# First M product half by half, q of block 0 pulled forward, and a last addition that alternates between row tiles

## What was changed

The first M product of block 0 goes through the two contraction halves e in turn: for each e all three products (high-high, low-high, high-low), where before all high-high products of both halves stood first. M of block 1 is no longer made right behind it but after q of block 0, so q(0,0) follows M of block 0 at once, m_hi part first and m_lo part second. M of pair 1 now comes before q(0,1), in the ring as well. M products of later pairs claim their two ring banks one by one and finish one bank before the other. The first x tiles are loaded, and cut, ahead of the second block of Wk; eight warm-up products instead of ten (two more behind the first Wk piece, as before). VectorE's and ScalarE's programs follow this order, and make_bias(2) stands two steps later. At the end, head 0 of both row tiles is added before head 1 of both, TensorE fills in that order, both tiles' statistics follow, and there is one square root and one reciprocal for both tiles.

```diff
--- before.py
+++ after.py
@@ -126,7 +126,7 @@
     BY_DVE = ITEMS - CP
     BY_POOL_TILES = 2 * BY_DVE
     STEPS = 2 * CP
-    WARM_UPS = 10
+    WARM_UPS = 8
 
 
     wk_pieces = [(0, slice(0, 1), slice(e, e + 1)) for e in range(T)] + [(0, slice(1, 2), slice(0, T))]
@@ -134,7 +134,7 @@
 
 
     def fill_numbers():
-        order = [("m", 0, 0), ("q", 0, 0), ("q", 0, 1), ("m", 1, 0), ("m", 2, 0)]
+        order = [("m", 0, 0), ("q", 0, 0), ("m", 1, 0), ("q", 0, 1), ("m", 2, 0)]
         order += [("q", 1, 0), ("m", 3, 0), ("s", 0, 0), ("q", 1, 1), ("s", 0, 1)]
         for r in range(2, CP + 1):
             order += [("q", r, 0), ("s", r - 1, 0), ("q", r, 1), ("s", r - 1, 1)]
@@ -225,7 +225,7 @@
         return ps[:, 2 * s + h, 0:d]
 
     def last_y_no(s, h):
-        return 2 * LAST + 2 * s + h
+        return 2 * LAST + 2 * h + s
 
     block = ctx.enter_context(nc.Block())
 
@@ -261,9 +261,9 @@
 
         load_wk(0)
         load_wk(1)
-        load_wk(2)
         for e in range(T):
             load_first_xt(e)
+        load_wk(2)
         load_wk(3)
         load_wk(4)
         load_wk(5)
@@ -308,54 +308,49 @@
             for _ in range(WARM_UPS):
                 pe.matmul(ps_m[:, 0:P], ident[:, :], ident[:, :], start=True, stop=True)
             pe.wait_ge(wk_in[0], 16)
-            for _ in range(WARM_UPS // 5):
+            for _ in range(WARM_UPS // 4):
                 pe.matmul(ps_m[:, 0:P], ident[:, :], ident[:, :], start=True, stop=True)
+
+        def m_product(c, blocks, out, a, b, e, t, **kw):
+            return pe.matmul(out.rearrange("p (k e) -> p k e", k=2)[:, blocks],
+                             (wq_hi, wq_lo)[a][:, e, t * P:(t + 1) * P], (wk_hi, wk_lo)[b][c % 2][:, blocks, e, :], **kw)
+
+        def stage_first_m(k):
+
+            blocks = slice(k, k + 1)
+            for e in range(T):
+                landed = T + 1 if k else e + 1
+                for a, b in ((0, 0), (1, 0), (0, 1)):
+                    pe.wait_ge((wq_hi_ready, wq_lo_ready)[a], e + 1)
+                    pe.wait_ge((wk_hi_ready, wk_lo_ready)[b], landed)
+                    for t in range(T):
+                        done = m_product(0, blocks, first_m(k)[:, t, :], a, b, e, t,
+                                         start=a == b == e == 0, stop=b == 1 and e == T - 1)
+            done.then_inc(second_filled if k else filled, 1)
 
         def stage_m(c):
             f = fill("m", c)
-            claim(f, 1)
-            for blocks in (slice(0, 1), slice(1, 2)) if c == 0 else (slice(0, 2),):
-
-                def landed(e):
-
-                    return next(n + 1 for n, (pair, part, es) in enumerate(wk_pieces)
-                                if pair == c and part == blocks and es.start <= e < es.stop)
-
-                def m_of(t):
-
-                    bank = ps_o[:, t, :] if blocks == slice(1, 2) else half_of(f, t)
-                    return bank.rearrange("p (k e) -> p k e", k=2)[:, blocks]
-
-                def product(t, a, b, e, **kw):
-                    return pe.matmul(m_of(t), (wq_hi, wq_lo)[a][:, e, t * P:(t + 1) * P],
-                                     (wk_hi, wk_lo)[b][c % 2][:, blocks, e, :], **kw)
-
+            claim(f, 0)
+            for at, t in enumerate(halves_of(f)):
+                if at:
+                    claim(f, 1)
+                for a, b in ((0, 0), (1, 0), (0, 1)):
+                    pe.wait_ge((wk_hi_ready, wk_lo_ready)[b], c + T + 1)
+                    for e in range(T):
+                        done = m_product(c, slice(0, 2), half_of(f, t), a, b, e, t,
+                                         start=a == b == e == 0, stop=b == 1 and e == T - 1)
+            done.then_inc(filled, 1)
+
+        def stage_first_q_high():
+
+            f = fill("q", 0, 0)
+            pe.wait_ge(block_hi_ready, 1)
+            for a in range(2):
+                if a:
+                    pe.wait_ge(evicted, fill("m", 0) + 1)
                 for e in range(T):
-                    pe.wait_ge(wq_hi_ready, e + 1)
-                    pe.wait_ge(wk_hi_ready, landed(e))
-                    for t in range(T):
-                        product(t, 0, 0, e, start=e == 0, stop=False)
-                for e in range(T):
-                    pe.wait_ge(wq_lo_ready, e + 1)
-                    for t in range(T):
-                        product(t, 1, 0, e, start=False, stop=False)
-                for e in range(T):
-                    pe.wait_ge(wk_lo_ready, landed(e))
-                    for t in range(T):
-                        done = product(t, 0, 1, e, start=False, stop=e == T - 1)
-                if blocks == slice(1, 2):
-                    done.then_inc(second_filled, 1)
-                else:
-                    done.then_inc(filled, 1)
-
-        def stage_first_q_high():
-
-            f = fill("q", 0, 0)
-            pe.wait_ge(evicted, fill("m", 0) + 1)
-            for e in range(T):
-                pe.wait_ge(first_xt_hi, e + 1)
-                for t in halves_of(f):
-                    for a in range(2):
+                    pe.wait_ge(first_xt_hi, e + 1)
+                    for t in halves_of(f):
                         pe.matmul(half_of(f, t), (m_hi, m_lo)[a][:, 0, e, t * P:(t + 1) * P],
                                   xt_cut(0, 0)[:, e, :], start=a == e == 0, stop=False)
 
@@ -563,32 +558,34 @@
             pe.wait_ge(wo_lo_ready, H)
             pe.wait_ge(evicted, fill("z", ITEMS - 1, 1) + 1)
             pe.wait_ge(o_hi_ready, LAST + 1)
-            for s in range(ST):
-                for h in range(2):
+            for h in range(2):
+                for s in range(ST):
                     for b in range(2):
                         last_y_product(s, h, 0, 0, b, start=b == 0, stop=False)
-            pe.wait_ge(o_lo_ready, LAST + 1)
+                if h == 0:
+                    pe.wait_ge(o_lo_ready, LAST + 1)
+                    for s in range(ST):
+                        last_y_product(s, h, 0, 1, 0, start=False, stop=False)
+            pe.wait_ge(o_hi_ready, LAST + 2)
             for s in range(ST):
-                for h in range(2):
-                    last_y_product(s, h, 0, 1, 0, start=False, stop=False)
-            pe.wait_ge(o_hi_ready, LAST + 2)
-            for h in range(2):
                 for b in range(2):
-                    last_y_product(0, h, 1, 0, b, start=False, stop=False)
+                    last_y_product(s, 0, 1, 0, b, start=False, stop=False)
             pe.wait_ge(o_lo_ready, LAST + 2)
-            for h in range(2):
-                last_y_product(0, h, 1, 1, 0, start=False, stop=True).then_inc(y_ps, 1)
-            for h in range(2):
+            for s in range(ST):
+                last_y_product(s, 0, 1, 1, 0, start=False, stop=True).then_inc(y_ps, 1)
+            for s in range(ST):
+                last_y_product(s, 1, 0, 1, 0, start=False, stop=False)
                 for b in range(2):
-                    last_y_product(1, h, 1, 0, b, start=False, stop=False)
-                last_y_product(1, h, 1, 1, 0, start=False, stop=True).then_inc(y_ps, 1)
+                    last_y_product(s, 1, 1, 0, b, start=False, stop=False)
+                last_y_product(s, 1, 1, 1, 0, start=False, stop=True).then_inc(y_ps, 1)
 
         warm_up()
-        stage_m(0)
+        stage_first_m(0)
         stage_first_q_high()
         stage_q_low(0, 0)
+        stage_first_m(1)
+        stage_m(1)
         stage_q(0, 1)
-        stage_m(1)
         stage_m(2)
         stage_q(1, 0)
         stage_m(3)
@@ -815,16 +812,16 @@
         cut_wq(0)
         cut_wk(1)
         cut_wq(1)
+        cut_first_xt(0)
+        cut_first_m(0)
+        cut_first_xt(1)
         cut_wk(2)
-        cut_first_m(0)
-        for e in range(T):
-            cut_first_xt(e)
-        cut_first_m(1)
         cut_wk(3)
         cut_q(0, 0)
+        cut_first_m(1)
         cut_wk(4)
+        cut_m(1)
         cut_q(0, 1)
-        cut_m(1)
         cut_wk(5)
         cut_m(2)
         cut_q(1, 0)
@@ -920,9 +917,8 @@
         cut_wo(LAST, 1)
         for t in range(T):
             cut_last_o(t)
-        for s in range(ST):
-            act.wait_ge(moments_ready, s + 1)
-            act.activation(std[:, s:s + 1], moments[:, s, 1:2], ACT.Sqrt, bias=eps[:, :]).then_inc(std_ready, 1)
+        act.wait_ge(moments_ready, ST)
+        act.activation(std[:, :], moments[:, :, 1], ACT.Sqrt, bias=eps[:, :]).then_inc(std_ready, 1)
 
     @block.gpsimd
     def _(pool):
@@ -1219,22 +1215,24 @@
         def add_last(s, h):
             dve.wait_ge(y_ps, last_y_no(s, h) + 1)
             dve.wait_ge(weight_ready, LAST + 1)
-            dve.wait_ge(y_added, 2 * ST * LAST + (2 * s + 1 if h else 0))
+            dve.wait_ge(y_added, 2 * ST * LAST + (s + 1 if h else 0))
             dve.scalar_tensor_tensor(acc[:, s, :], y_last(s, h), weight[:, h, s:s + 1],
                                      acc[:, s, :], ALU.mult, ALU.add).then_inc(y_added, 1)
 
         def normalise():
```

(22 more changed lines are left out.)

## The computation

```python
def L0(x, adj, Wq, Wk, Wv, Wout):      # n = 2048, d = 256, h = 8 heads
    q = (x @ Wq).reshape(h, n, d)
    k = (x @ Wk).reshape(h, n, d)
    v = (x @ Wv).reshape(h, n, d)
    a = einsum('hnd,hmd->hnm', q, k) * d ** -0.5 + adj + adj
    a = where(adj == 0.0, -1000000.0, a)
    a = softmax(a, axis=-1)
    a = where(adj == 0.0, 0.0, a)
    out = einsum('hnm,hmd->hnd', a, v).transpose(1, 0, 2).reshape(n, h * d)
    return out @ Wout
out = layernorm(x + L0(x, adj, Wq, Wk, Wv, Wout), axis=-1, eps=1e-5)
```

## Baseline

| | |
|---|---|
| median of 3 executions | 400.91 us (400.37 to 401.13) |
| profiled execution, its own time | 399.48 us |
| its span, slowest core (all cores 396.2 to 397.8) | 397.8 us |
| PE busy | 387.5 us (97%) |
| DVE busy | 261.2 us (66%) |
| ACT busy | 167.7 us (42%) |
| POOL busy | 187.2 us (47%) |
| granted TensorE clock, mean by core | 0.995 to 0.998 |
| PE busy in 0 to 2, 7 to 8, 10 to 12 us | 0.10, 0.41, 1.69 us |
| PE busy in 391.4 to 398 us | 0.00 us |

### Profiler output for the unedited kernel

One profiled execution on the slowest core, in us unless ns is written; L12 is line 12 of the kernel. 1 busy time (PEld: TensorE's weight loads), 2 busy tenths in 40 slices (PEclk: granted clock), 3 DMA queues, 4 the chain that ended last, 5 costly groups with the idle time before them and its releaser, 6 DMA issues.

```text
span 397.8 us, 5795 instructions; the slowest of 8 cores (396.2 to 397.8 us)
## 1 busy us (share of the span) xinstructions
PE 387.5 (97%) x1784; PEld 321.1 (81%) x1784; DVE 261.2 (66%) x304; ACT 167.7 (42%) x201; POOL 187.2 (47%) x115
## 2 busy tenths in 40 slices
PE   7999999999999999999999999999999999999993
PEld 6777888888888888888888888888888888878883
DVE  1778977789657485664647296753738576988634
ACT  3643431364433427244251726416160715575521
POOL 0378843459544518365361807537180802357210
PEclk9999999999999999999999999999999999999999
DMA  7992000010000001200000001200000000001000
GB/s 183 328 307 81 2 0 2 0 53 2 1 2 0 0 2 54 81 1 28 0 0 2 0 2 55 75 5 26 2 0 0 2 0 2 26 2 26 0 2 26
DMA packets 5212, 13.73 MB, mean 35 GB/s; under 512 B 576, under 2 KB 1344, under 8 KB 5184
## 3 DMA queue, kind: packets, MB, share of 16 engines
q1 hardware_dynamic: 4896, 13.11, 10.3%
q10 hardware_dynamic: 288, 0.26, 0.4%
HBM read 13.11 MB, written 0.26 MB: 34 GB/s over the span
## 4 chain that ended last, share of the span: by engine, by line
PE 92%; DVE 2%; issue 2%; ACT 2%; DMA 2%; DVEq 0%; ACTq 0%
PE ps_o L455 22%; PE ps_ring L400 21%; PE ps_ring L426 21%; PE ps_ring L378 14%; PE ps_ring L390 7%; PE ps_ring L330 3%; DMA wo_raw<-wq_t 2%; PE ps_o L545 2%; PE ps_misc L540 1%; PE ps_ring L545 1%; PE ps_ring L359 1%; ACT logits L776 1%; PE ps_misc L518 0%; PE ps_misc L511 0%; DVE acc L1223 0%
## 5 line engine op out<-in xcount | busy, mean ns | idle before, releaser
L978 POOL TENSOR_TENSOR logits<-logits,maxes 128x1024 f32<-128x1024 f32 x23 | 55.0, 2407 | 91.0 <-DVE keymax L1124 59.9
L793 ACT ACTIVATE z_hi<-ps_ring 128x1024 fp32r<-128x1024 f32 (+1 forms) x35 | 29.2, 854 | 105.7 <-PE ps_ring L426 105.6
L1094 DVE TENSOR_TENSOR qk_lo<-ps_ring,qk_hi 128x1024 fp32r<-128x1024 f32 (+1 forms) x34 | 34.6, 1034 | 51.6 <-ACT qk_hi L751 51.6
L1161 DVE TENSOR_TENSOR z_lo<-ps_ring,z_hi 128x1024 fp32r<-128x1024 f32 (+1 forms) x35 | 34.7, 1007 | 22.8 <-ACT z_hi L793 22.7
L1110 DVE TENSOR_TENSOR logits<-ps_ring,bias 128x1024 f32<-128x1024 f32 (+1 forms) x39 | 39.5, 1027 | 12.8 <-PE ps_ring L400 11.6
L1153 DVE TENSOR_TENSOR p_lo<-logits,p_hi 128x1024 fp32r<-128x1024 f32 x32 | 43.0, 1366 | 4.0 <-ACT p_hi L782 3.9
L751 ACT ACTIVATE qk_hi<-ps_ring 128x1024 fp32r<-128x1024 f32 (+1 forms) x34 | 29.0, 870 | 36.4 <-PE ps_ring L390 36.3
L426 PE MATMUL ps_ring<-p_hi,xa_hi 128*128 128x512 f32 x128 | 40.0, 394 | 0.2
L426 PE MATMUL ps_ring<-p_hi,xa_lo 128*128 128x512 f32 x128 | 39.5, 390 | 0.0
L1124 DVE TENSOR_TENSOR keymax<-keymax,logits 128x512 f32<-128x512 f32 x48 | 34.1, 711 | 6.4 <-DVE logits L1110 3.8
L776 ACT ACTIVATE logits<-logits 128x1024 f32<-128x1024 f32 x32 | 33.8, 1056 | 10.7 <-DVE logits L1148 8.5
(11 more groups left out here) (177 smaller groups left out, 718.7 us busy)
## 6 DMA issues: line engine op xcount, KB each, us to landing
bias<-adj_t SPq DMA_DIRECT2D x4, 512.0 KB, 11.9
wo_raw<-wout SPq DMA_DIRECT2D x8, 256.0 KB, 3.0
logits<-wv SPq DMA_DIRECT2D x4, 512.0 KB, 11.0
staging<-x_n SPq DMA_DIRECT2D x4, 512.0 KB, 3.4
logits<-wk_t SPq DMA_DIRECT2D x3, 512.0 KB, 9.3
staging<-x_t SPq DMA_DIRECT2D x3, 512.0 KB, 3.3
staging<-x_t SPq DMA_DIRECT2D x2, 256.0 KB, 6.9
logits<-wk_t SPq DMA_DIRECT2D x2, 128.0 KB, 5.6
```

Source lines behind the costliest of these rows:

```text
L978: pool.tensor_tensor(tile, tile, maxes[h][:, :].unsqueeze(1).to_broadcast([P, WIDE // R, R]), ALU.subtract).then_inc(shifted, 1)
L1094: done = dve.tensor_tensor(lo, ps[:, banks, :].rearrange("p t (h r) -> p t h r", h=2), hi, ALU.subtract)
L1161: done = dve.tensor_tensor(lo, ps[:, banks, :].rearrange("p t (k r) -> p t k r", k=2), hi, ALU.subtract)
```

## Timing with the edit

Slower: a run takes 1.2% more time than it did.

The changed kernel takes 405.83 us against 400.32 us before, medians of six executions each: ratio 1.0124 (95% interval 1.0103 to 1.0145), slower by about 5 us (the medians lie 5.5 us apart), where 1.2 us less was forecast. Its executions also scatter more, 402.94 to 406.60 us against 399.72 to 401.13 us. The profiled one took 405.86 us; its cores lie between 398.0 and 404.2 us, where before they lay between 396.2 and 397.8.

The account below looks back on a forecast made before the run. TensorE, busy for 387.5 of 397.8 us, was taken to set the time. Gains of 0.8 us at the start and 0.45 at the end, summed as 1.2 us of 400.9, gave 399.7 us, range 399.0 to 400.7.

Parts of the forecast that it names:

- two warm-ups that end before the first Wk piece lands anyway: At the start: dropping these two products was taken to change nothing, the number of products otherwise staying the same.
- M of block 1 behind q: At the start: q(0,0) ends near 13.5 us, block 1's 1.4 us of M comes behind it; net gain 0.3 us.
- x's low half: At the start: it now ends the wait, as ScalarE and VectorE cut m, x and the second Wk block in a row.
- q was to start 1.2 us earlier: At the start: q with m_hi alone can start near 10.7 us, where before it started at 11.93.
- M of block 0 half by half: At the start: taking the contraction halves in turn should end M about 0.25 us earlier.
- the later make_bias(2): VectorE cuts q sooner, which should take away most of the 0.43 us stall at 38.86 us.
- Claims bank by bank: At the start: claiming banks singly, with q(0,1) behind M of pair 1, removes some 0.2 us of small stalls.
- The end: First addition to last normalisation: the dependent chain of 5.02 us falls to 4.5 to 4.6 us, a gain of 0.45.
- The other side: VectorE's and ScalarE's new order delays q's eviction and pair 1's M; stall near 15 to 20 us, 401.6 us; slower: chance 0.07.

## Looking back

### Why the prediction was wrong

**The main cause: TensorE's clock at the start, on the slowest core.** The change takes work out of TensorE's first 12 us: two warm-up products, and the M of block 1, which had filled the wait between the first M and q. TensorE then stands idle in pieces, first behind the warm-ups and then for 0.9 us and more behind the first M, and some cores first reach 2.4 GHz late (10.3 to 16.8 us on four cores of one execution, 4.9 to 7.9 us before) or fall back to 1.2 GHz at 8 to 12 us and do M or q at half speed. Six of eight cores did one or the other in one execution of the changed kernel and five of eight in another; none did in the kernel before. In an execution of the changed kernel that took 403.80 us, the slowest core (402.2 us) had its clock at 0.50 while it was busy for 5.86 us at the start, after 3.3 us in which it was busy for 1.23; that costs 2.9 us. Its three cores whose clock stayed full at the start and behind the late wait ended at 397.0 to 397.1 us, like those of the kernel before (396.2 to 397.8). Filling the same stretches with unneeded products, with the late wait below removed and ten warm-ups, brought the kernel from 1.0022 (0.9997 to 1.0047) to 0.9993 (0.9979 to 1.0007) of before; in the profiled execution no core's clock fell back, and the cores ended within 1.2 us of each other, not 2.8. These two were measured on different chips and their intervals overlap, so the gain in time is likely, not sure. The kernel before with only the two warm-ups taken away takes 1.0027 (1.0010 to 1.0044). By the ratios of one chip the start is the larger part: with the late wait removed the kernel took 1.0090 of before (three executions), and with the new end alone it takes 0.9981, so by estimate about 1.1% lies at the start, against some 0.5% for the late wait (1.0073 to 1.0022).

The Trainium skill, page "TensorE: Matmul & The Clock Gate", section "What's actually happening", says that half clock is the default and that activity releases it; the traces agree, with 0.50 granted after the sparse stretches and 1.00 after dense ones. Not every pause is followed by half clock, though: two cores of the changed kernel waited 2.06 and 2.23 us behind the first M and stayed full.

**The step that failed first: "two warm-ups that end before the first Wk piece lands anyway".** They were priced as work, and as work they cost nothing. But with eight, TensorE stops at about 5.65 us, and the first Wk piece lets it go on at 5.3 to 7.1 us, the first weights at 5.7 to 8.2. The four cores on which it waited for that piece, 0.73 to 1.49 us, are the four that rose late. What the two warm-ups do is keep the engine busy until the data are there. Putting them back, with the late wait removed in both kernels, moved the ratio from 1.0090 (1.0060 to 1.0121) to 1.0022 (0.9997 to 1.0047).

**The second: M of block 1 behind q, forecast as a net gain of 0.3 us.** That q would wait for m's cut and no longer for x's, and that block 1's M would come behind q(0,0), was right. x's low half, which was to end the wait, held nothing up: TensorE ran into it without a gap. The prediction's own figures give no gain either: q(0,0) ending near 13.5 us and 1.4 us of M behind it make 14.9, where before q(0,1) began at 14.74. And q was to start 1.2 us earlier (10.7, not 11.93); from the first real product it starts after 3.23 us in the mean of seven cores at full clock, against 3.89 before, 0.66 us earlier. M of block 0 half by half, put at 0.25 us, takes 2.11 us in that mean against 2.14.

Where the clock stays full, the way from the start of q(0,0) to the first score product grows to 17.9 us from 17.2 to 17.6, as 1.4 us of M came into it and some 0.9 us of waits and small gaps went, and q(0,0) begins earlier by hardly more than that way grew. From the first real product to the first score product it takes 20.6 to 21.9 us, 21.15 in the mean of the seven cores at full clock in the run with ten warm-ups, against 20.7 to 21.9, 21.2 in the mean, before: nothing gained that counts. And the gap left behind the first M is what the clock falls into.

**The third: the later make_bias(2), forecast to save most of a 0.43 us wait.** (make_bias(c) is one VectorE operation on 128x1024 elements that builds the mask bias of a pair; here it stands two steps later.) It does save that wait, and makes one of 1.8 us some 7 to 11 us later. VectorE then has make_bias(2), a maximum and make_bias(3) in one row ahead of the cut of q(2,0), which TensorE needs for its bank: 6.62 us from the addition of logits to that cut, against 4.23 with one bias product in the row. Beside GpSimd's work the two bias operations take 1.62 and 2.31 us, where without it one takes 1.22 us, and the maximum takes 1.78 us, where in the shorter row it took 0.77, also with GpSimd at work. From the first score product to the first z product TensorE takes 55.3 us in place of 53.9, 1.4 us more on every core whose clock stays full there. On some cores the pause is followed by half clock, under which TensorE is busy for 3.3 us: 1.65 us more. Putting the operation back, with ten warm-ups in both kernels, moved the ratio from 1.0073 to 1.0022. The Trainium skill, page "SBUF — State Buffer", section "Who interferes with whom", says that a VectorE instruction with two SBUF inputs contends with a GpSimd instruction that reads SBUF; the trace agrees, as the cut with one input in PSUM takes 1.21 us beside the same GpSimd work.

**Claims bank by bank, forecast 0.2 us.** The small stalls between the fills are gone: the products of pair 1's M, q(0,1) and pair 2's M run on without a gap. They are contained in the 21.15 us above; no run took them alone, so the 0.2 us is neither shown nor refuted.

**The end: right, and larger than forecast.** Forecast 0.45 us, measured 0.7 us with that part alone (398.43 against 399.14 us, 0.9981). The term that was too small is that of neighbours that do not depend on each other: four additions take 1.66 us in a row (two dependent ones took 1.07), both statistics 0.74 and both normalisations 0.73 where one takes 0.43 and 0.41.

**The other side was named for the wrong place.** The prediction's strongest way to a slower kernel was a new wait at 15 to 20 us, 401.6 us. There is none there. A new wait came at 45 to 50 us, and the larger loss is no wait at all but products at half speed. Also, the sum was made on one core; the metric is the slowest of eight, and a fall of the clock that hits each core by chance nearly always hits one.

**What stays open.** In the first profile of the changed kernel the granted clock was 0.81 for 15 us on die 0 and 8 us on die 1 after 20 us, worth 2.8 and 1.5 us. Measured again, the changed kernel showed no such stretch and took 1.0087 (1.0058 to 1.0115) of before, where the first measurement gave 1.0124 (1.0103 to 1.0145). In all six executions of the first measurement the best core of die 0 has a mean clock of 0.990 to 0.992, in the four of the second 0.994 to 0.997, so the stretch was probably in all six, and it is the likely difference; the intervals overlap, so chance is not excluded. What brought it on was not found, nor whether the change has a part in it.

### What to carry to other kernels

Before taking filler or work away from TensorE's start, ask what the engine does in its place: a gap of a microsecond that is off the path can be paid in clock right behind it, and on 8 cores the unluckiest one sets the time. When an operation is put later on a busy in-order engine, look at what it now stands in a row with, and take its duration from rows where the same neighbour (here GpSimd) is at work. A chain of short dependent steps at the end is shortened by giving each step an independent neighbour.

### What was not expected of the hardware

- The record of granted clock starts with the first rise. Ahead of it 1.00 is printed even where 512-column products stand 0.46 us apart in place of 0.23; only their spacing tells.
- One pause of 1.8 to 2.5 us in an otherwise full stretch was followed by half clock on some cores of a run (two of eight in one, one of eight in two others) and by nothing on the rest, one of which had paused for 2.41 us.
- A level of 0.81 came and went while TensorE was busy all the time: 15.00 of 15.00 us at 0.81, then 9.70 of 9.70 at 1.00. The Trainium skill, page "TensorE: Matmul & The Clock Gate", section "Seeing it yourself", tells of a limiter that grants 13/16 to a whole die under dense products on three or more cores and holds it while the load lasts. The level and the die agree (0.81 on all four cores of each); that it lasts does not, and in the same stretch of the kernel before and of seven other runs it does not appear.
